# A two-layer graph attention kernel: longer key runs, the last tile transposed by TensorE, and work placed elsewhere

### What is the reference?

```python
# x: 2048 x 256, adj: 2048 x 2048 of 0 and 1, W_stack: 2 x 256 x 512, all float32
def _gat_layer(x, W, adj):
    proj = x @ W
    Wh, Ws = jnp.split(proj, 2, axis=-1)
    scores = Wh @ Ws.T
    a = jax.nn.softmax(scores, axis=-1) * adj
    out = a @ Wh
    out = out + x
    return jax.nn.leaky_relu(out, 0.01)

y = x
for l in range(2):
    y = _gat_layer(y, W_stack[l], adj)
out = layernorm(x + y)      # over the last axis, eps 1e-05
```

### Which lines change?

The keys of a bank come in runs of 64 instead of 32. VectorE's transposes then read every second column, a key-major tile holds every second key of 256, and the projections load their weights with stride two and write the Wh tiles in that order. The last tile of layer 2 is scored in natural key order, isn't moved by DMA, and is transposed by TensorE into the score banks; ScalarE rounds it and VectorE makes its rest. In layer 2 the normalisation of most tiles goes from VectorE to ScalarE, with GpSimd making the shift from the mean. The second weight product goes from before the queries of layer 1 to behind projection 6, projection 7 behind the third score, and six more idle transposes of `ident` stand behind the first weight transposes. In VectorE's order `add_values` and `leaky_relu` go one place back, and `aggregate` goes behind the first mask.

```diff
-    WARM_UP = 12
+    WARM_UP, STAY_WARM = 12, 6
 ...
-        m_bank = [scores[:, 0, :], scores[:, 2, :]]
+        m_bank = [scores[:, 0, :], tp[:, 0, :]]
 ...
         def keys_of_bank(keys, k, c):
-            return keys[:, k, :].rearrange("p (m c r) -> p c m r", c=C, r=BLK)[:, c, :, :]
+            return keys[:, k, :].rearrange("p (m c r) -> p c m r", c=C, r=2 * BLK)[:, c, :, :]
+        LAST = L * T - 1
+        def natural(l, s):
+            return isinstance(s, int) and l * T + s == LAST
+        def keys_of_tile(keys, k, h, i, e):
+            return keys[:, k, pair_cols(4 * h + i)].rearrange("p (q e) -> p e q", e=2)[:, e, :]
+        def wh_part(v):
+            h, f, e = v // 4, v // 2 % 2, v % 2
+            return h, f, e, slice(JB * (2 * h + e) + 2 * f, JB * (2 * h + e) + 2 * f + 2)
 ...
 # GpSimd
+            def shift_of_mean(t, b):
+                pool.wait_ge(neg_mean_ready, t + 1)
+                pool.wait_ge(inv_std_ready, t + 1)
+                nc.gpsimd.tensor_tensor(shift[:, b:b + 1], neg_mean[:, b:b + 1], inv_std[:, b:b + 1],
+                                        ALU.mult).then_inc(shift_ready, 1)
 ...
 # ScalarE
+            def normalise(t, b):
+                act.wait_ge(shift_ready, t + 1)
 ...
+                nc.scalar.activation(normed[:, b, :], resid[:, b, :], ACT.Identity, bias=shift[:, b:b + 1],
+                                     scale=inv_std[:, b:b + 1]).then_inc(normed_ready, 1)
+            def round_last(j):
+                act.wait_ge(last_transposed, j + 1)
+                act.wait_ge(probsT_used, C * (LAST - 1) + j + 1)
+                nc.scalar.copy(probsT_hi[:, j, :], scores[:, j, :]).then_inc(last_hi_ready, 1)
 ...
                 if scoring:
                     exponentials(l, s, b)
-                    move_last_quadrants(l, s, b)
+                    if not natural(l, s):
+                        move_last_quadrants(l, s, b)
 ...
 # VectorE
                     nc.vector.transpose(
-                        probsT[:, j, :].rearrange("p (m a q) -> p a m q", m=JB, a=A),
-                        moved[:, b, :, j * P:(j + 1) * P].rearrange("p a (m r) -> p a m r", m=JB)
+                        probsT[:, j, :].rearrange("p (i a q) -> p a i q", i=JB, a=A),
+                        moved[:, b, :, (j // 2) * D:(j // 2 + 1) * D].rearrange("p a (i r e) -> p e a i r", i=JB, e=2)
+                        [:, j % 2, :, :, :]
                     ).then_inc(probsT_ready, 1)
+            def rest_of_last(j):
+                dve.wait_ge(last_hi_ready, j + 1)
+                nc.vector.tensor_tensor(probsT_lo[:, j, :], scores[:, j, :], probsT_hi[:, j, :].bitcast(F32),
+                                        ALU.subtract).then_inc(last_split, 1)
 ...
+                if scoring:
+                    maximum(l, s, b, 0)
                 if finishing:
                     add_values(l, s - 3, 1 - b)
                 if scoring:
-                    maximum(l, s, b, 0)
+                    maximum(l, s, b, 1)
 ...
                 if last and finishing:
                     statistics(s - 3, 1 - b)
-                    dve.wait_ge(stats_ready, s - 2)
-                    if not (first and s < 4):
-                        normalise(s - 4, b)
-                    aggregate(1 - b)
+                    if not scoring:
+                        await_statistics(s)
+                        aggregate(1 - b)
                 if scoring:
-                    mask(l, s, b)
+                    mask(l, s, b, finishing)
 ...
 # TensorE
             def project(l, v):
 ...
+                    hi, lo = ([keys_of_tile(a, k, h, 2 * f + i, e) for k in range(K)] for a in (keys_hi, keys_lo))
                     for k in range(K):
-                        nc.tensor.matmul(dst, keys_hi[:, k, cols], wa_hi[:, l, k, :], start=(k == 0), stop=False)
+                        nc.tensor.matmul(dst, hi[k], wa_hi[:, l, k, :], start=(k == 0), stop=False)
 ...
+            def transpose_last():
+                for j in range(C):
+                    h, e = j // 2, j % 2
+                    pe.wait_ge(masked, C * LAST + 2 * h + 2)
+                    for i in range(JB):
+                        block = probs[:, pair_cols(4 * h + i)].rearrange("p (q e) -> p e q", e=2)[:, e, :]
+                        mm = nc.tensor.transpose(scores[:, j, i * P:(i + 1) * P], block, ident[:])
+                    mm.then_inc(last_transposed, 1)
 ...
             transpose_x(0, 7)
-            make_m(1)
             queries(0, 1)
 ...
                 project(l, 6)
+                if l == 0:
+                    make_m(1)
+                score(l, 2, 0)
                 project(l, 7)
-                score(l, 2, 0)
                 weigh(l, 0, 0)
 ...
                     weigh(l, T - 3, 1)
+                    transpose_last()
                     weigh(l, T - 2, 0)
                     weigh(l, T - 1, 1)
```

More of the change, by code:

```diff
@@ L85, in gat_resnorm_kernel @@
         inv_std = sb("inv_std", [P, 2])
+        neg_mean = sb("neg_mean", [P, 2])
+        shift = sb("shift", [P, 2])
         minus_half = sb("minus_half", [P, 1])
+        minus_one = sb("minus_one", [P, 1])
         eps = sb("eps", [P, 1])
@@ L124, in gat_resnorm_kernel @@
         probsT_split = sem("probsT_split")
+        last_transposed = sem("last_transposed")
+        last_hi_ready = sem("last_hi_ready")
+        last_split = sem("last_split")
         probsT_used = sem("probsT_used")
@@ L134, in gat_resnorm_kernel @@
         inv_std_ready = sem("inv_std_ready")
+        neg_mean_ready = sem("neg_mean_ready")
+        shift_ready = sem("shift_ready")
         normed_ready = sem("normed_ready")
@@ L215, in _ @@
                 for s in range(T - 2, T):
-                    move_quadrants(l, s, s % 2)
+                    if not natural(l, s):
+                        move_quadrants(l, s, s % 2)
                     if last:
@@ L232, in _ @@
             nc.gpsimd.memset(minus_half[:], -0.5).then_inc(consts_ready, 1)
+            nc.gpsimd.memset(minus_one[:], -1.0).then_inc(consts_ready, 1)
             nc.gpsimd.memset(eps[:], EPS).then_inc(consts_ready, 1)
-            pool.wait_ge(consts_ready, 4)
+            pool.wait_ge(consts_ready, 5)
             def split_wa(l):
@@ L268, in inverse_std, with negative_mean @@
                 pool.wait_ge(var_eps_ready, t + 1)
+                if not (isinstance(t, int) and t < 2):
+                    pool.wait_ge(normed_ready, t - 1)
                 nc.gpsimd.tensor_tensor(inv_std[:, b:b + 1], var_eps[:, b:b + 1], minus_half[:],
                                         ALU.pow).then_inc(inv_std_ready, 1)
+            def negative_mean(t, b):
+                pool.wait_ge(mean_var_ready, t + 1)
+                nc.gpsimd.tensor_tensor(neg_mean[:, b:b + 1], mean_var[:, b, 0:1], minus_one[:],
+                                        ALU.mult).then_inc(neg_mean_ready, 1)
+            def shift_of_mean(t, b):
[3 more added lines that the diff above has]
+                                        ALU.mult).then_inc(shift_ready, 1)
             def step(l, s, b, split_next=True, values=True, finishing=True):
@@ L286, in step @@
                 if finishing and l == L - 1:
+                    negative_mean(s - 3, 1 - b)
                     inverse_std(s - 3, 1 - b)
+                    shift_of_mean(s - 3, 1 - b)
             split_wa(0)
@@ L299, in _ @@
                 step(l, T - 1, 1, split_next=False)
-                step(l, T, 0, split_next=False)
-                step(l, T + 1, 1, split_next=False)
                 if l < L - 1:
+                    step(l, T, 0, split_next=False)
+                    step(l, T + 1, 1, split_next=False)
                     add_x(l, T - 1, 1)
                 else:
+                    split_probsT(l, T - 2, 0)
+                    split_probsT(l, T - 2, 1)
+                    add_x(l, T - 3, 1)
+                    split_probsT(l, T - 2, 2)
+                    split_probsT(l, T - 2, 3)
+                    add_resid(T - 3, 1)
+                    inverse_std(T - 3, 1)
+                    add_x(l, T - 2, 0)
+                    add_resid(T - 2, 0)
+                    inverse_std(T - 2, 0)
                     inverse_std(T - 1, 1)
@@ L323, in wh_round @@
                 act.wait_ge(wh_ready, l * U + v + 1)
-                nc.scalar.copy(wh[:, 2 * v:2 * v + 2, 0:D], by_k(pv[:, v % 2, :])).then_inc(wh_hi_ready, 1)
+                *_, tiles = wh_part(v)
+                nc.scalar.copy(wh[:, tiles, 0:D], by_k(pv[:, v % 2, :])).then_inc(wh_hi_ready, 1)
             def store_y(l, n):
@@ L363, in round_probsT @@
                 nc.scalar.copy(probsT_hi[:, j, :], probsT[:, j, :]).then_inc(probsT_hi_ready, 1)
+            def normalise(t, b):
+                act.wait_ge(shift_ready, t + 1)
+                if not (isinstance(t, int) and t < 2):
+                    act.wait_ge(out_stored[b], 8 * (t - b))
```

(131 more changed lines are left out.)

3 lines of the change are left out of this document (1 added, 2 removed).

### What did one profiled run look like?

How to read it: one execution, slowest core, us unless ns; L and a number is a source line. 1 busy time by engine, 2 the same in 40 slices (tenths; PEclk the granted TensorE clock), 3 DMA queues, 4 the chain that set the end, 5 groups by cost and what they waited for, 6 DMA issues and landing times.

```text
span 453.7 us, 7977 instructions
## 1 busy us (share of the span) xinstructions
PE 432.0 (95%) x2212; PEld 360.7 (80%) x2212; DVE 344.7 (76%) x639; ACT 207.6 (46%) x494; POOL 248.6 (55%) x250
## 2 busy tenths in 40 slices
PE   6979999999999999999998999999999999999684
PEld 6968878888888888888787877788887878788574
DVE  2544787887888777788543578998999999899963
ACT  3522454455555545454523345544545454544530
POOL 2101055555565656554640016877777777777785
PEclk9999999999999999999999999999999999999978
DMA  8400675657666666666400275767666666666421
GB/s 269 194 0 1 162 222 180 198 167 216 194 193 193 183 190 180 191 185 181 134 1 0 53 208 171 202 174 203 187 202 188 199 191 199 188 201 181 118 67 35
DMA packets 34165, 72.64 MB, mean 160 GB/s; under 512 B 9056, under 2 KB 13152, under 8 KB 30048
## 3 DMA queue, kind: packets, MB, share of 16 engines
q1 hardware_dynamic: 28000, 63.99, 47.0%
q10 hardware_dynamic: 6144, 8.40, 7.3%
HBM read 36.70 MB, written 2.10 MB: 86 GB/s over the span
## 4 chain that ended last, share of the span: by engine, by line
PE 68%; DVE 14%; POOL 6%; issue 3%; ACT 3%; ACTq 2%; DMA 2%; POOLq 0%; SPq 0%; DVEq 0%
PE pv L780 19%; PE pv L787 11%; PE scores L764 9%; PE scores L762 9%; PE scores L763 9%; DVE probs L510 5%; POOL probsT_lo L251 4%; DVE bank_max L495 4%; ACTq L384 2%; PE scores L743 2%; PE scores L745 2%; PE scores L744 2%; DMA x_all<-in_x_dram 2%; DVE wh L482 1%; PE tp L708 1%
## 5 line engine op out<-in xcount | busy, mean ns | idle before, releaser
L251 POOL TENSOR_TENSOR probsT_lo<-probsT,probsT_hi 128x512 fp32r<-128x512 f32 x128 | 168.5, 1343 | 3.1 <-ACT probsT_hi L363 3.1
L780 PE MATMUL pv<-wh,probsT_hi 128*128 128x512 f32 x496 | 137.1, 398 | 5.0 <-ACT probsT_hi L363 5.0
L371 ACT ACTIVATE probs<-scores,neg_max 128x512 f32<-128x512 f32 x128 | 86.4, 689 | 97.0 <-DVE neg_max L500 96.9
L510 DVE TENSOR_TENSOR probs<-probs,adj_sb 128x512 f32<-128x512 f32 x128 | 97.8, 814 | 18.1 <-ACT probs L371 17.8
L246 POOL TENSOR_TENSOR yT_lo<-yT,yT_hi 128x256 fp32r<-128x256 f32 x32 | 23.7, 739 | 158.5 <-ACT yT_hi L344 158.5
L780 PEld LDWEIGHTS pv<-wh,probsT_hi 128*128 128x128 f32 x496 | 87.7, 191 | 20.2 <-issue 6.2
L762 PE MATMUL scores<-keys_hi,yT_hi 128*128 128x512 f32 x256 | 102.6, 401 | 0.0
L764 PE MATMUL scores<-keys_hi,yT_lo 128*128 128x512 f32 x256 | 102.6, 401 | 0.0
L763 PE MATMUL scores<-keys_lo,yT_hi 128*128 128x512 f32 x256 | 102.3, 400 | 0.0
L787 PEld LDWEIGHTS pv<-wh,probsT_lo 128*128 128x128 f32 x512 | 77.6, 191 | 17.1 <-POOL probsT_lo L251 7.4
L495 DVE TENSOR_REDUCE bank_max<-scores 128x1 f32<-128x512 f32 x128 | 82.8, 679 | 10.7 <-PE scores L764 10.3
(11 more groups left out here) (67 smaller groups left out, 353.8 us busy)
## 6 DMA issues: line engine op xcount, KB each, us to landing
adj_sb<-in_adj_dram SPq DMA_DIRECT2D x32, 1024.0 KB, 5.2
moved<-probs SPq DMA_DIRECT2D x384, 64.0 KB, 2.0
moved<-probs ACTq DMA_DIRECT2D x128, 64.0 KB, 2.2
out_dram<-normed SPq DMA_DIRECT2D x16, 128.0 KB, 4.8
moved<-in_L_gnn_W_stack_dram SPq DMA_DIRECT2D x2, 512.0 KB, 7.2
x_all<-in_x_dram SPq DMA_DIRECT2D x2, 512.0 KB, 7.7
x_all<-in_x_dram SPq DMA_DIRECT2D x1, 768.0 KB, 9.9
x_all<-in_x_dram SPq DMA_DIRECT2D x1, 256.0 KB, 2.8
```

The lines of the kernel that those rows point to most:

```text
L251: nc.gpsimd.tensor_tensor(probsT_lo[:, j, :], probsT[:, j, :], probsT_hi[:, j, :].bitcast(F32), ALU.subtract).then_inc(probsT_split, 1)
L371: nc.scalar.activation(probs[:, c * BANK:(c + 1) * BANK], scores[:, c, :], ACT.Exp, bias=neg_max[:, b:b + 1], accum_out=bank_sum[:, b, c:c ...
L510: nc.vector.tensor_tensor(chunk, chunk, allowed, ALU.mult).then_inc(masked, 1)
L780: nc.tensor.matmul(pv[:, b, :], hi, wh[:, m, :], start=first and i == 0, stop=False)
```

### How long did it take before?

| what | value |
|---|---|
| profiled execution, time | 455.54 us |
| span in the profile | 453.7 us |
| TensorE busy (PE) | 432.0 us, 95% |
| VectorE busy (DVE) | 344.7 us, 76% |
| GpSimd busy (POOL) | 248.6 us, 55% |
| ScalarE busy (ACT) | 207.6 us, 46% |
| longest wait of L780 (weighing) for ScalarE's rounded probsT | 3.6 us |
| wait of L691 (weight product) for VectorE's rest of wT | 0.8 us |
| wait of L743 (queries) for VectorE's m_lo | 1.5 us |

### What was predicted before the run?

The prediction took TensorE to bound both layers. Its terms, 4 (runs) + 5 (end) + 2 (start) + 1 = 12 us, led from 453 to 441 us; it predicted 441.5 us, range 434 to 449.

### Did it help?

Run time went down by 3.2%.

The kernel takes 438.77 us (median of 4 runs, 437.71 to 439.75) against 452.91 us: ratio 0.9678, 95% interval 0.9623 to 0.9733, 14.1 us less. The profiled execution took 437.71 us (span 435.8). The profiled execution of before was on the long side of its runs (455.54 us), so the two spans differ by 17.9 us, more than the times do.

The account below looks back on a forecast made before the run.

Parts of the forecast that it names:

- TensorE bounds both layers: Both layers: TensorE is the limit, busy 69.28 of 70 us in layer 2, so gains must come from its instructions or waits.
- The runs: Score products: 11 ns is a cost of each run, so runs of 64 save 5 ns on 768 products, about 4 us.
- The normalisation: Layer 2: VectorE no longer normalising one tile per step returns at most about 2 us; 1 us in the sum.
- The end: Last tiles of layer 2: filled wait holds the clock, 2.7 us; tile 15's dropped work, 2 to 3 us; together about 5.
- The start: Second weight product's waits, 0.8 + 1.5 us, go; last projection behind third score saves perhaps 1 us per layer; about 2 us.
- The way to slower: Layer 2: stride-two reads slow VectorE's transposes by half, about 0.9 us on 16 steps, near 458 us; slower by over 1%: 0.04.

### Why was the prediction right in its time and wrong in a main step?

Forecast: 441.5 us, range 434 to 449. Measured: 438.77 us, 14.1 us less than before. The main cause is the waits that the change takes off three paths, the end first. Put back one at a time in the kernel after, the old end costs 4.6 us (443.36 us), VectorE's normalisation in layer 2 3.5 us (442.25), the early second weight product 3.0 us (441.81) and the runs of 32 keys 2.1 us (440.85). With the 1.7 us at the change of layers, which the traces show but no run isolates, that is 14.9 us. The interval of the kernel after is about 2.5 us wide to either side, so the single costs are that uncertain by the times; the stage lengths in the traces (4.95 us for the end, 2.8 for the product, 2.6 for layer 2's twelve middle steps with the normalisation back, 2.2 over all stages for the runs) bear them out. That the forecast came within 2.7 us is in part luck: of its terms the runs gave 2.1 us where it had 4, the normalisation 3.5 where it had 1, the start 3.0 where it had 2, and 1.7 us it did not have at all.

- **"TensorE bounds both layers": wrong for layer 2**, and this is the step that failed. It was read from a busy time of 69.28 of 70 us. But the shorter scores, put alone into the kernel before, left the step of layer 2 (one score's start to the next) at 11.58 us (11.52 before), while TensorE's own work fell to 11.07 us. The step was set by a loop through VectorE, ScalarE's queue and GpSimd, in which the mask waited behind the normalisation and the aggregate: with these two put back into the kernel after, and GpSimd's two operations for them left out, the step went from 11.28 to 11.60 us. Records of TensorE overlap and their ends are modelled; a wait of 0.2 to 0.8 us per weighing hardly shows in them. The Trainium skill, Perfetto Trace Analysis, in Identifying the Most-Contended Engine, warns that matmul busy share is no good measure of how close TensorE is to its limit; this case agrees (98.81 of 100 us busy between 290 and 390 us in the kernel with the runs of 64 alone, at a step 0.5 us above TensorE's need). By the Trainium skill's advice there, to optimise the engine with the highest occupancy first and to judge TensorE by its weight loads, VectorE comes first: 92.56 us of those 100 us against 80.47 us. Taking work from VectorE is what shortened the step, though its busy time stayed (92.52 us after).
- **The runs: the mechanism was half right, the yield by accident near.** Forecast was half of 11 ns on every score, 4 us. The surcharge vanishes wholly at 64 keys, which by itself would be 8 us, but in the main only layer 1 collects it: 2.9 us with the runs of 64 alone in the kernel before, 2.1 us on top of the rest. The sum and the cause of its size were both off.
- **The normalisation: mis-sized.** Forecast "at most about 2 us", 1 us in the sum. With it back on VectorE the kernel took 442.25 us, 3.5 us more, of which 2.6 us stand in layer 2's twelve middle steps.
- **The end: right.** Forecast about 5 us from the filled wait, the held clock and the work that the last tile no longer needs; putting the old end back cost 4.6 us. In that run the granted clock was 0.86 and 0.66 in two stretches behind TensorE's waits of 3.3 and 1.6 us, and the slower clock made up about 2 us of the cost (forecast 2.7); in the kernel after the clock is 1.00 in the corresponding stretch (412 to 424 us). The Trainium skill, TensorE: Matmul & The Clock Gate, in Part 1 on the clock gate, states that an idle TensorE falls to half its clock and that activity restores it; the trace agrees.
- **The start: mis-sized.** Forecast about 2 us, from two waits for the second weight product (0.8 and 1.5 us) that go, the product's own time staying, and perhaps 1 us per layer for the later place of projection 7; these terms come to 4.3 us, not 2. With the product put back ahead of the queries the kernel took 441.81 us, 3.0 us more. The first wait did not go: in the kernel after, the queries wait 0.9 us for the same VectorE result. What went is the wait of 1.5 us, and the product's own time, about 1.4 us, which falls into a wait of 1.2 us that its new place has otherwise. Projection 7 gave nothing up to the first weighing of layer 2: 23.37 us from the first score, with the old place (the runs of 64 alone) and with the new one. Up to the fourth score it is 28.96 against 29.42 us, so it gave at most 0.5 us there.
- **The way to slower: didn't come.** Strided transposes were priced as the danger, near 458 us; its own terms, 0.9 us on 16 steps on top of 441, give 455. The transposes take 674 ns either way. The Trainium skill, SBUF — State Buffer, in Door 1: The DMA port swizzle, in its note on cachelines, lets fp32 reads stride up to four elements without loss; the transposes agree with it.
- **Not foreseen:** the transposition of x ahead of projection 2 at the change of layers, which fills a wait of 1.6 us there: 1.7 us.
- **Left open:** in the profile of before the clock was 0.79 between 9 and 17 us, after a wait of 2.2 us for x, and the stretch up to the first score was 1.5 us longer than in the kernel with the runs of 64 alone. That kernel, also without the six idle transposes, held 1.00 there when its wait for x was 1.0 us and ended at 7.91 us, so what those transposes give wasn't told apart from the arrival of x. Nor was it tested what the later place of VectorE's `add_values` gives by itself.

### What carries over to other kernels?

Before pricing a shorter matmul, compare the length of a step with what TensorE alone needs for it (products times their start-to-start interval), and read the chain of waits inside that stage: where the step is longer and the chain goes round other engines, only work taken out of that loop counts. Two levers on the same stage don't add: the gain ends where the next limit stands. Here TensorE needs 11.07 us a step with runs of 64 and 11.29 with runs of 32, and the loop that is left, now through GpSimd's subtractions and its addition of the residual, takes 11.28. And a short product that waits for its inputs is best put where the engine waits in any case.

### What was unexpected of the hardware?

Reading 512 fp32 keys as the moving operand in runs of 16 or 32 cost 14 or 10 ns a product over 228 ns; runs of 64, 128 and 512 cost nothing. Loading weights with stride two left the projections where they were: the 11 intervals between the starts of a projection's 12 products take 1.31 to 1.32 us in most projections of the kernels before and after.
